# Attention block on one core: VectorE turns the row sums and shares a subtraction, ScalarE and GpSimd split the copies of q and k

### What does this kernel compute?

```python
# x: (8, 768, 32, 32) fp32; 12 heads of 64; s = 1024 positions
xn = group_norm(x, G=32, eps=1e-5)
xs = xn.reshape(b, c, s).transpose(0, 2, 1)
qkv = xs @ in_proj_w.T + in_proj_b
q, k, v = split_heads(qkv)                      # each (8, 12, 1024, 64)
scores = einsum('bhqd,bhkd->bhqk', q, k) / sqrt(64)
attn = softmax(scores, axis=-1)
out = einsum('bhqk,bhkd->bhqd', attn, v)
out = out_of_heads(out) @ out_proj_w.T + out_proj_b
return x + out.transpose(0, 2, 1).reshape(b, c, h, w)
```

### Which lines change?

VectorE transposes `sums` into `ps_m` with its own transpose, which turns blocks of 32x32 within their place, and reduces the result over each block, in step 0 of the next head (before: eight TensorE transposes in step 0 and the reduction in step 1). TensorE transposes the 128x32 partial sums in step 1; VectorE adds four groups of those and takes the reciprocal in step 2 (before: TensorE transposed the inverse, and VectorE copied it). In steps 0 and 1 of a head VectorE subtracts the first 512 columns of `pl` and GpSimd the other 512. ScalarE makes the second copy of q right behind the first; GpSimd makes the second copy of k after its subtraction of that step, where it copied both before it.

```diff
     UNIT = CT * P
+    BLOCK = 32
+    BLOCKS = S // BLOCK
     LAG = 2
...
+
+    SHARED = (0, 1)
     PH = 3
...
+
+    def shared(s):
+
+        return s // KT * len(SHARED) + sum(t <= s % KT for t in SHARED) if s >= 0 else 0
...
         max_row = sb("max_row", [KT, P], F32R)
-        den = sb("den", [P, KT])
-        dinv = sb("dinv", [P, KT])
-        inv_row = sb("inv_row", [KT, P])
+
+        part = sb("part", [P, BLOCKS])
+        den = sb("den", [BLOCKS, BLOCK])
+        inv_row = sb("inv_row", [BLOCKS, BLOCK])
         oh = sb("oh", [P, HALF], F32R)
...
         p_lo = sem("p_lo")
+        p_lo_first = sem("p_lo_first")
         p_sum = sem("p_sum")
         pv = sem("pv")
-        den_turned = sem("den_turned")
+        sums_turned = sem("sums_turned")
+        part_done = sem("part_done")
+        part_turned = sem("part_turned")
         den_done = sem("den_done")
-        inv_turned = sem("inv_turned")
         inv_copied = sem("inv_copied")
-        den_inv = sem("den_inv")
         bot = sem("bot")
...
                 sp.wait_ge(inv_copied, hd + 1)
-                sp.dma_start(inv_dram[hd % 2].rearrange("(t p) -> t p", p=P), inv_row[:]).then_inc(inv_out, 16)
+                sp.dma_start(inv_dram[hd % 2].rearrange("(c k) -> c k", k=BLOCK), inv_row[:]).then_inc(inv_out, 16)
                 sp.wait_ge(inv_out, 16 * (hd + 1))
...
             sp.wait_ge(p_lo, TILES)
+            sp.wait_ge(p_lo_first, shared(TILES - 1))
             sp.wait_ge(p_sum, added(TILES - 1))
...
                 pool.wait_ge(qk_hi, 2 * nth[c])
-                nc.gpsimd.tensor_copy(qa[D:P, h, half_of(i)], qa[0:D, h, half_of(i)]).then_inc(q_dup, 1)
-                pool.wait_ge(q_dup, nth[c])
                 nc.gpsimd.tensor_copy(kb[0:D, h, half_of(i)], ka[D:P, h, half_of(i)]).then_inc(k_dup, 1)
...
                 b, pair = divmod(n, PAIRS)
-                if g % 2 == 0:
-                    c = slots[n][g // 2 - 1] if g else slots[n - 1][7] if n else chains[4]
-                    if c and c[0] == "qk":
-                        wait(pool, p_lo, s)
-                        wait(pool, o_norm, NH * (n if g >= 8 else n - 1))
-                        wait(pool, o_lo, NH * (n - 1) + (2 if g > 8 else 1 if g > 6 else 0))
-                        duplicate(c)
                 if n and g in (6, 8):
...
                 wait(pool, pv, s - 1)
-                nc.gpsimd.tensor_tensor(pl[:, s % 2, :], p_f[:, s % 2, :], ph[:, s % PH, :].bitcast(F32), ALU.subtract).then_inc(p_lo, 1)
+                cols = half_of(1) if s % KT in SHARED else slice(0, S)
+                nc.gpsimd.tensor_tensor(pl[:, s % 2, cols], p_f[:, s % 2, cols], ph[:, s % PH, cols].bitcast(F32),
+                                        ALU.subtract).then_inc(p_lo, 1)
+                if g % 2 == 0:
+                    c = slots[n][g // 2 - 1] if g else slots[n - 1][7] if n else chains[4]
+                    if c and c[0] == "qk":
+                        pool.wait_ge(p_lo, s + 1)
+                        wait(pool, o_norm, NH * (n if g >= 8 else n - 1))
+                        wait(pool, o_lo, NH * (n - 1) + (2 if g >= 8 else 0))
+                        duplicate(c)
                 if b + 1 < B and pair == PARTS and g == 10:
...
                                              bias=ball[rows, col:col + 1]).then_inc(qk_hi, 1)
+                    act.wait_ge(qk_hi, 2 * nth[c])
+                    nc.scalar.activation(qa[D:P, h, half_of(i)], qa[0:D, h, half_of(i)], ACT.Copy).then_inc(q_dup, 1)
                 elif name == "v":
...
                     wait(act, p_lo, s - 1)
+                    wait(act, p_lo_first, shared(s - 2))
                     wait(act, p_sum, added(s - 1 if s % KT == 2 else s - 2))
...
                 last = n < N and b + 1 < B and pair == PAIRS - 1
-                if hd and t == 1:
-                    dve.wait_ge(den_turned, hd)
-                    nc.vector.tensor_reduce(den[:], ps_m[:].rearrange("p (t k) -> p t k", k=P), AX_X, ALU.add).then_inc(den_done, 1)
-                    dve.wait_ge(den_done, hd)
-                    nc.vector.reciprocal(dinv[:], den[:]).then_inc(den_inv, 1)
                 if t == 7 and hd + 1 < HEADS:
...
                 if hd and t == 2:
-                    dve.wait_ge(inv_turned, hd)
+                    dve.wait_ge(part_turned, hd)
+                    nc.vector.tensor_reduce(den[:], ps_m[0:BLOCKS, 0:P].rearrange("c (b k) -> c k b", k=BLOCK), AX_X,
+                                            ALU.add).then_inc(den_done, 1)
+                    dve.wait_ge(den_done, hd)
                     wait(dve, inv_out, 16 * (hd - 1))
-                    nc.vector.tensor_copy(inv_row[:], ps_m[0:KT, 0:P]).then_inc(inv_copied, 1)
+                    nc.vector.reciprocal(inv_row[:], den[:]).then_inc(inv_copied, 1)
                 maxes = MAXES.get(t, ()) if hd + 1 < HEADS else ()
...
                     if t == 1:
-                        wait(dve, den_turned, hd)
+                        wait(dve, sums_turned, hd)
                     else:
...
                     read_q(c)
+                if hd and t == 0:
+
+                    dve.wait_ge(p_sum, (KT - 1) * hd)
+                    dve.wait_ge(max_copied, min(hd + 1, HEADS))
+                    nc.vector.transpose(ps_m[:], sums[:]).then_inc(sums_turned, 1)
+                    dve.wait_ge(sums_turned, hd)
+                    nc.vector.tensor_reduce(part[:], ps_m[:].rearrange("p (c k) -> p c k", k=BLOCK), AX_X, ALU.add).then_inc(part_done, 1)
                 first = D * ((hd - 1) % 2)
...
                     nc.vector.tensor_tensor(o_rows, ps_o[first:first + D, :], o_rows, ALU.add).then_inc(o_added, 1)
+                if s < TILES and t in SHARED:
+                    dve.wait_ge(p_hi, s + 1)
+                    wait(dve, pv, s - 1)
+                    nc.vector.tensor_tensor(pl[:, s % 2, half_of(0)], p_f[:, s % 2, half_of(0)],
+                                            ph[:, s % PH, half_of(0)].bitcast(F32), ALU.subtract).then_inc(p_lo_first, 1)
                 if s < TILES and b + 1 < B and 1 <= pair <= PARTS and g in STAT_STEPS:
...
                 pe.wait_ge(p_lo, u + 1)
+                pe.wait_ge(p_lo_first, shared(u))
                 for i in range(NH):
...
                         run_chain(c, js[1:])
-                if hd and t == 0:
-
-                    pe.wait_ge(p_sum, (KT - 1) * hd)
-                    wait(pe, max_copied, min(hd + 1, HEADS))
-                    if s < TILES and b + 1 < B and pair == PARTS and g == 8:
-                        pe.wait_ge(mean_read, b + 2)
-                    for k in range(KT):
-                        last = nc.tensor.transpose(ps_m[:, k * P:(k + 1) * P], sums[:, k * P:(k + 1) * P], ident[:])
-                    last.then_inc(den_turned, 1)
                 if hd and t == 1:
-                    pe.wait_ge(den_inv, hd)
-                    nc.tensor.transpose(ps_m[0:KT, 0:P], dinv[:], ident[:]).then_inc(inv_turned, 1)
+                    pe.wait_ge(part_done, hd)
+                    nc.tensor.transpose(ps_m[0:BLOCKS, 0:P], part[:], ident[:]).then_inc(part_turned, 1)
                 if t == 6 and hd + 1 < HEADS:
...
                 if s < TILES and b + 1 < B and pair == PARTS and g in (7, 9):
-                    pe.wait_ge(*((max_done, KT * (2 * n + 2)) if g == 7 else (den_inv, 2 * n + 1)))
+                    pe.wait_ge(*((max_done, KT * (2 * n + 2)) if g == 7 else (part_done, 2 * n + 1)))
                     mean(b + 1, g // 9)
```

### What did one profiled run look like?

The page is one execution under the profiler, slowest core; times in us unless marked ns, Lnnn a source line. Parts: engine busy times, 40 slices in busy tenths (PEclk is TensorE's granted clock), DMA queues, the critical chain, the costliest instruction groups (busy, mean ns, idle before and its releaser), DMA issues.

```text
span 3764.8 us, 45148 instructions
## 1 busy us (share of the span) xinstructions
PE 3602.1 (96%) x15968; PEld 2859.6 (76%) x15968; DVE 2811.4 (75%) x2707; ACT 2236.7 (59%) x2422; POOL 2458.3 (65%) x1360
## 2 busy tenths in 40 slices
PE   7899899999999999999999999999999999999998
PEld 5667677777777777777787777877777777777876
DVE  6788877778777777777777777777777777777772
ACT  4656655556656565656656656655565656665652
POOL 2666676666766666667666766666666766676763
PEclk9999999999999999999999999999999999999999
DMA  3322333333323333233322333324333233322343
GB/s 102 100 89 89 108 112 105 115 114 123 120 98 125 103 119 119 96 134 113 132 99 99 130 112 127 101 101 138 114 108 112 99 137 103 125 96 85 121 151 127
DMA packets 184575, 423.25 MB, mean 112 GB/s; under 512 B 21920, under 2 KB 32800, under 8 KB 184352
## 3 DMA queue, kind: packets, MB, share of 16 engines
q1 hardware_dynamic: 184352, 420.37, 33.1%
HBM read 326.18 MB, written 93.72 MB: 112 GB/s over the span
## 4 chain that ended last, share of the span: by engine, by line
PE 75%; DVE 10%; ACT 5%; POOL 4%; issue 3%; DMA 1%; SPq 0%; POOLq 0%; DVEq 0%; ACTq 0%
PE ps_c L885 23%; PE ps_m L915 10%; PE ps_s L996 8%; PE ps_s L998 8%; PE ps_o L945 8%; PE ps_o L948 8%; PE ps_c L903 7%; DVE sums L812 4%; POOL pl L556 3%; ACT work L651 2%; PE ps_m L1030 2%; DVE nmx L737 2%; POOL qa L518 1%; ACT work L662 1%; DVE xl L699 1%
## 5 line engine op out<-in xcount | busy, mean ns | idle before, releaser
L556 POOL TENSOR_TENSOR pl<-work,ph 128x1024 fp32r<-128x1024 f32 x768 | 1873.1, 2439 | 1154.0 <-DVE sums L812 835.5
L651 ACT ACTIVATE work<-ps_s 128x1024 f32<-128x1024 f32 x768 | 785.0, 1022 | 1053.6 <-PE ps_s L998 1049.3
L737 DVE TENSOR_REDUCE nmx<-ps_m 128x1 f32<-128x1024 f32 x764 | 932.8, 1221 | 366.2 <-PE ps_m L915 366.1
L812 DVE TENSOR_TENSOR sums<-sums,work 128x1024 f32<-128x1024 f32 x576 | 890.3, 1546 | 107.7 <-ACT work L651 104.7
L655 ACT ACTIVATE ph<-work 128x1024 fp32r<-128x1024 f32 x768 | 815.2, 1061 | 24.3
L915 PE MATMUL ps_m<-ka,qa 128*128 128x512 f32 x1528 | 506.1, 412 | 96.3 <-POOL qa L518 48.7
L996 PE MATMUL ps_s<-qa,ka 128*128 128x512 f32 x1536 | 511.8, 414 | 20.0 <-DMA qb<-max_row 19.0
L945 PE MATMUL ps_o<-ph,v 128*128 128x512 f32 x1536 | 485.9, 397 | 8.0 <-DVE work L825 6.5
L998 PE MATMUL ps_s<-qb,kb 65*128 65x512 f32 x1536 | 486.9, 398 | 0.0
L948 PE MATMUL ps_o<-pl,v 128*128 128x512 f32 x1536 | 482.5, 395 | 3.6 <-POOL pl L556 3.6
L885 PE MATMUL ps_c<-xh,wqk_h 128*128 128x512 f32 x1152 | 452.6, 393 | 10.4 <-DVE xl L699 8.0
(11 more groups left out here) (144 smaller groups left out, 4608.3 us busy)
## 6 DMA issues: line engine op xcount, KB each, us to landing
w_h<-wo_hi_scratch SPq DMA_DIRECT2D x86, 384.0 KB, 4.3
w_l<-wo_lo_scratch SPq DMA_DIRECT2D x86, 384.0 KB, 5.4
wqk_h<-w_hi_scratch SPq DMA_DIRECT2D x84, 384.0 KB, 4.1
wqk_l<-w_lo_scratch SPq DMA_DIRECT2D x84, 384.0 KB, 4.5
work<-inv_scratch SPq DMA_DIRECT2D x96, 256.0 KB, 3.6
o_scratch<-oh SPq DMA_DIRECT2D x94, 256.0 KB, 2.0
o_scratch<-ol SPq DMA_DIRECT2D x94, 256.0 KB, 2.3
work<-x_dram SPq DMA_DIRECT2D x90, 256.0 KB, 3.1
```

Source lines behind the costliest of these rows:

```text
L556: nc.gpsimd.tensor_tensor(pl[:, s % 2, :], p_f[:, s % 2, :], ph[:, s % PH, :].bitcast(F32), ALU.subtract).then_inc(p_lo, 1)
L651: nc.scalar.activation(p_f[:, s % 2, :], ps_s[:], ACT.Exp, scale=SCALE).then_inc(p_exp, 1)
L737: nc.vector.tensor_reduce(nmx[:, hd % 2, m:m + 1], bank[:], AX_X, ALU.max, negate=True).then_inc(max_done, 1)
L812: nc.vector.tensor_tensor(sums[:], p_f[:, (s - 1) % 2, :] if t == 1 else sums[:], p_f[:, s % 2, :], ALU.add).then_inc(p_sum, 1)
```

### How long did it take before?

| what | value |
|---|---|
| median of 3 runs | 3765.5 us |
| profiled execution, its own time | 3766.6 us |
| its span | 3764.8 us |
| granted TensorE clock, mean | 0.991 of full |
| TensorE (PE) busy | 3602.1 us, 96% |
| VectorE (DVE) busy | 2811.4 us, 75% |
| GpSimd (POOL) busy | 2458.3 us, 65% |
| ScalarE (ACT) busy | 2236.7 us, 59% |

### What was predicted before the run?

The prediction took TensorE, busy 96% of the span, to bound the kernel. Its sum was 3765.5 - 98 (transposes) - 25 (copies) + 48 (new waits) = about 3690 us, range 3645 to 3740.

### Did it help?

The kernel needs nearly the same time, 0.25% more.

The changed kernel takes 3774.38 us (median of 10 runs, 3769.96 to 3778.08) against 3765.14 us before: ratio 1.0025, 95% interval 1.0015 to 1.0035. It is slower by a quarter of a percent, although eight TensorE transposes a head are gone. The profiled execution took 3769.96 us with a span of 3767.8 us, so the two traces differ by 3.0 us only; what they show is a large gain and a large loss that cancel.

What follows compares the result with a forecast made beforehand.

Steps and rivals of the forecast that it cites:

- Removing the transposes: TensorE's eight transposes of the sums hold it 1.02 us in a head; removing them saves about 98 us over 96 heads.
- The copies of q and k: Third step: ScalarE making q's second copy saves half of TensorE's 48.7 us of waits for GpSimd's copy, 25 us.
- the transpose: VectorE's added 128x1024 transpose, estimated at 1.23 us; with the reduction behind it, fits the first step's 1.94 us idle.
- The halves: VectorE's two added halves of the subtraction, 0.8 us each; the second stands ahead of the copy of the inverse.
- the new wait of TensorE for the inverse: TensorE's maximum waits for the inverse behind VectorE's second half: 32 us plus 16 us, 48 us added in the sum.
- the first of these two terms: About 1 us of new wait in the third of the heads that also take statistics, 32 us.
- The second: 0.25 us of new wait in each of the other 64 heads, 16 us.
- the gate's slack: At the inverse, no slack in the head shown: the copy ended at 1525.77, TensorE's maximum began at 1525.83.
- The strongest way to the other side: VectorE's transpose over 2 us, halves contended, every head's maxima 1.6 us late: about 3797 us; slower overall had chance 0.09.

### Why was the prediction wrong?

The forecast was 3690 us, 2% faster; measured were 3774.4 us against 3765.1. The main cause: VectorE's half of the subtraction in the second of a head's eight steps stands in its queue ahead of the inverse of the row sums, and in the third step TensorE's first maximum (its first matmuls for the next head's row maxima) waits for that inverse. Without this half alone the kernel takes 3704.1 us, 70 us less; that wait of TensorE falls from 100.6 to 31.7 us.

Removing the transposes, forecast at 98 us: the mechanism held, the size did not. The first step became 0.76 us shorter on average, 73 us over 96 heads. The 1.02 us of the forecast was the time that the eight weight loads span in the trace before, not what the step loses.

The copies of q and k, forecast at 25 us: the wait of 48.7 us for GpSimd's copy did vanish, but moved alone the copies gave 4.5 us (ratio 0.9986), because VectorE's reduction of the maximum is the next gate, one step later. They pay with the turning: turned sums alone took 3772.2 us, turned sums and moved copies 3698.5 us, since a TensorE that comes 0.8 us earlier meets GpSimd's copy first (94.6 us of wait for it with the turning alone).

What VectorE gets: the transpose was forecast well, at 1.23 us, and took 1.24 us. The halves were put at 0.8 us and took 1.19 us on average: 0.69 us in the 54 cases with GpSimd at work for under 0.1 us beside them, 1.39 us in the other 138.

The step that failed is the new wait of TensorE for the inverse: "about 1 us" in the third of the heads that also take statistics, 32 us, and 0.25 us in the other 64, 16 us. The gate was the right one, and so was the first of these two terms: in the 28 heads with statistics the third step grew by 0.9 us and the wait came to 33.9 us. The second was far too small: 60 of the other 68 heads waited as well, 66.7 us in all. The third steps of all heads grew by 78 us (0.81 us on average), 51 us of it in these 68, although the waits for q's copy were gone; by the forecast they would have grown by 23 us, the 48 us of wait less the 25 us of the copies.

The forecast took the gate's slack from where TensorE arrived before; but removing TensorE's work makes it arrive 0.8 us earlier, and VectorE's queue does not move with it. In one head looked at VectorE needed 11.2 us from the first step to the inverse with 3.4 us idle before, and 11.3 us with 0.18 us idle after: its idle time was counted as room, and it was used up. Six of the other heads, one in each of six images, wait for the variance that ends the next image's statistics, which stands behind the half as well; that wait and the lower clock after it (granted 0.67 in the one looked at) make 24 of the 78 us.

So the sum was 84 us off: 25 us by the transposes (73 and not 98) and 55 us by the third steps (78 longer and not 23). What is left is about the 4 us by which the profiled execution, from which these steps are read, ran under the median.

The strongest way to the other side had been named as a late inverse in every head, from a VectorE transpose of over 2 us and halves slowed by GpSimd, ending at about 3797 us. The transpose was not slow, the halves were, and TensorE waited for the inverse in 88 heads.

The granted clock (0.985 against 0.991) is not the main cause: with TensorE turning the sums as before and the halves and copies as in the change, it was 0.993 and the kernel took 3781.7 us. About 0.006 of the span, 23 us, is the most that it could hold, and in the six heads with the variance it fell right behind TensorE's wait, so it is at least in part a share of the loss above and not beside it. When the wait went, the clock came back: without the second step's half it was 0.988 to 0.991 in four runs, without both halves 0.989 to 0.992, before 0.989 to 0.991.

The two loads on VectorE cost more together than alone: the halves cost 23 us over the copies alone when TensorE turns the sums (3781.7 against 3758.6 us), 76 us when VectorE does (3774.4 against 3698.5 us).

### What carries over to other kernels?

When work is taken from the bounding engine, look for the next semaphore at which it meets another engine, and ask whether that engine's queue gets earlier too; if not, the saved time turns into a wait there. Idle time of an in-order helper is room only if what is put in does not stand ahead of what the bounding engine waits for, and moving it behind only helps if its own reader is not due before. Here the two useful parts (the turning and the copies) are worth 1.7% together and about nothing each alone (0.3% slower and 0.1% faster), while the second step's half of a subtraction, moved to relieve GpSimd, whose subtraction TensorE hardly waited for (3.6 us in all before), cost all of it.

### What did the runs show of the hardware?

VectorE's transpose of 128x1024 fp32 (in blocks of 32x32, from SBUF, the memory of the operands, into the matmul banks) took 1.24 us, what a reduction of the same size took (1.22 us). The groups after (count, busy us, mean ns):

```profile
L848 DVE TENSOR_TENSOR pl<-work,ph 128x512 fp32r<-128x512 f32 x192 | 228.6, 1191 | 7.4 <-ACT ph L669 5.9
...
L837 DVE STREAM_TRANSPOSE ps_m<-sums 128x1024 f32<-128x1024 f32 x96 | 119.3, 1242 | 0.1
L839 DVE TENSOR_REDUCE part<-ps_m 128x32 f32<-128x1024 f32 x96 | 117.5, 1224 | 3.3
```

Splitting a subtraction between VectorE and GpSimd made them slow each other: VectorE's half took 0.69 us alone and 1.39 us beside GpSimd's work; GpSimd's half took 1.29 us with no half of VectorE's beside it (30 cases), and 1.38 us on average and up to 1.80 us with one. So the two halves ran almost one after the other: in one head's first step the two took 1.84 us from the start of GpSimd's to the end of VectorE's, where alone they take 1.29 and 0.69 us. There VectorE's half took 1.53 us beside this instruction of GpSimd's timeline; in the second step it took 0.69 us, begun 0.1 us before GpSimd's ended:

```profile
1510.02 1.29 POOL L559 TENSOR_TENSOR pl<-work,ph 128x512 fp32r<-128x512 f32 x1 [1.91 <-ACT ph L669]
```

The Trainium skill says on its page "SBUF — State Buffer", section "Who interferes with whom", that a VectorE instruction with two inputs in that memory contends with a GpSimd instruction that reads it, and that the order of issue decides which of the two blocks. The trace agrees: in that first step GpSimd's half began 0.31 us earlier, took the same 1.29 us as in the second step, and VectorE's was the longer one.
